# Attention row maxima: one product and one copy per query chunk, spread to the heads through a DRAM scratch, turned two key tiles sooner

## The chip, the cores and the metric

The kernel runs on the eight cores of one Trainium2 chip. Each core works on one image of the batch by itself, so no core waits for another. The time of an execution is the device time in microseconds (us) of the slowest core; three runs of the kernel before gave 954.47, 957.17 and 956.3 us, median 956.3.

## The reference, cut to what matters

The program is a similarity convolution, a conformer-like block and a mixture of experts over 3136 tokens of 64 channels (`T = 56 * 56`). The change lies in the attention of the block, which has 4 heads of 16 channels and a relative bias:

```python
scores = jnp.einsum('bhqd,bhkd->bhqk', q, k) * hd ** (-0.5)
...
attn = jax.nn.softmax(scores + bias[None], axis=-1)
o = jnp.einsum('bhqk,bhkd->bhqd', attn, v).transpose(0, 2, 1, 3).reshape(B, T, D)
```

The softmax needs, for every query and head, the maximum of the scores over all 3136 keys, subtracted before the exponential.

## The kernel before, in words

**Chunks and tiles.** The queries are cut into seven chunks, `AWIDTHS = [192, 384, 512, 512, 512, 512, 512]`, numbered i = 0 to 6. Inside a chunk there are `KT = 25` key tiles of 128 keys, j = 0 to 24. In a tile, TensorE (PE) makes the scores of each of the 4 heads (`pe_scores`, L1027, four products of 32 keys each), ScalarE (ACT) takes the exponential (`act_chunk`, L1065), and PE multiplies the exponentials of tile j - 3 by the values (`pe_values`, L997). Scores go to three PSUM banks in turn (`EXP_SLOTS = 3`), n = 4j + head counts them in a chunk.

**Two passes over the scores.** The maximum of a chunk must be known before its first exponential. So while chunk i is in work, PE also makes the scores of chunk i + 1 with queries on the partitions (`pe_max_step`, L735, two products of 448 keys a step), and VectorE (DVE) reduces each step to maxima (`dve_max_step`, L747). A full chunk has 56 such steps, chunk 1 has 42. Two bank pairs serve them. `steps_at` spreads them over the tiles: chunk i + 1 over the first `KT - TURN_TILES` tiles, and the first steps of chunk i + 2 (`ahead`) over the last `TURN_TILES` tiles.

**Order on PE.** `ORDER` gives the order within a tile: "01aV2bc3" is the scores of heads 0 and 1, the max steps of part a, the product with the values (V), the scores of head 2, the steps of parts b and c, the scores of head 3. In the last chunk it is "V0123", without steps. Engines run their own queues in order and meet at semaphores.

**The turn.** When all steps of chunk i + 1 are reduced, DVE makes the maxima (L755), scales them (L757) and splits them into a high and a low float16 column in `XM` (L759, L761), 32 columns per query tile and head with only two in use. At the end of tile 23, PE turns them into rows (`pe_max_rows`, L769): one product for each head and each 128 queries, 16 for a full chunk, into a fourth role of one of the three score banks. ACT then copies two rows for each head into rows `MROW` and `MROW + 1` of `QB` (`act_max_rows`, L780, four copies), ahead of its exponentials of tile 24. The scores of the next chunk subtract the maximum through these two extra rows of the contraction. `ROWS_N` is the count n at which the bank is taken; the scores of n = `ROWS_N + 2` wait for the four copies (`mq_ready`).

**SyncE (SP)** has nothing to do in this part; its DMA queue is idle from the scatter of the queries and keys (L943) to the gate rows of the experts (L1616, L1623).

Of the kernel before, what the change touches and what calls it, by code (L numbers as in the profile page):

```python
# [76 lines left out]
def build(nc, x, tables, trig, iota, sel, params, dw, w_conv, w_f1u, w_f1d, w_f2u, w_f2d,  # L77
          wqk, wv, wo, w_pw1, w_pw2, w_gate, b_gate, w_e1, w_e2, w_e3, out):
    with ExitStack() as ctx:
# [115 lines left out]
        qm_zeroed, qm_ready, lone_set, qp_ready = isem("qm_zeroed"), isem("qm_ready"), isem("lone_set"), isem("qp_ready")  # L195
        high_landed, low_landed = isem("high_landed"), isem("low_landed")
        st_ready, exp_ready, o_part, o_copied = [isem(n) for n in ("st_ready", "exp_ready", "o_part", "o_copied")]
        max_ready, mstep, mrow_ready, mq_ready = [isem(n) for n in ("max_ready", "mstep", "mrow_ready", "mq_ready")]
        max_read = [isem("max_read_even"), isem("max_read_odd")]
        den_ready, lden_ready, rden_ready, on_ready, proj_ready = [  # L200
# [549 lines left out]
        def dve_max_of_chunk(dve, m):  # L750
            n, steps = max_columns(m), steps_before(m + 1)
            for slot in range(2):

                dve.wait_ge(max_read[slot], 1 + (steps + 1 - slot) // 2)
            dve.tensor_reduce(mx[:, 0:n], pmx[:, 0:n, :], AX.X, ALU.max).then_inc(mstep, 1)  # L755
            dve.wait_ge(mstep, m * 4 + 1)
            dve.tensor_scalar(mx[:, 0:n], mx[:, 0:n], -1.0 / MSCALE, None, ALU.mult).then_inc(mstep, 1)  # L757
            dve.wait_ge(mstep, m * 4 + 2)
            dve.tensor_copy(XM[:, 0:n, 0], mx[:, 0:n]).then_inc(mstep, 1)  # L759
            dve.wait_ge(mstep, m * 4 + 3)  # L760
            dve.tensor_tensor(XM[:, 0:n, 1], mx[:, 0:n], XM[:, 0:n, 0], ALU.subtract).then_inc(mstep, 1)  # L761

        def pe_max_rows(pe, m, bank):

            pe.wait_ge(mstep, m * 4 + 4)
            for h in range(HEADS):
                out_rows = slice(32 * h, 32 * h + 32)
                for t in range(full_tiles(m)):
                    mm = pe.matmul(ps[out_rows, bank, ATILE * t:ATILE * (t + 1)], XM[:, max_column(m, t, h), :], ident16[:, :],  # L769
                                   start=True, stop=True)  # L770
                if half_tile(m):
                    half = slice(HTILE * (h % 2), HTILE * (h % 2 + 1))
                    mm = pe.matmul(ps[out_rows, bank, AWIDTHS[m] - HTILE:AWIDTHS[m]], XM[half, HEADS * full_tiles(m) + h // 2, :],
                                   ident16[half, half], start=True, stop=True)
            mm.then_inc(mrow_ready, 1)

        def act_max_rows(act, m, bank):
            act.wait_ge(mrow_ready, m + 1)
            for h in range(HEADS):
                act.activation(QB[MROW:MROW + 2, h, chunk(m)], ps[32 * h:32 * h + 2, bank, 0:AWIDTHS[m]], ACT.Copy).then_inc(mq_ready, 1)  # L780


        with nc.Block() as block:
            QKBANK, VBANK = [0, 1], [2, 7]
# [9 lines left out]
            def _(pe):  # L794
# [39 lines left out]
                                project_values(g)  # L834

                pe.wait_ge(qk_copied, 2 * NQC)
                pe_max_rows(pe, 0, QKBANK[0])

            @block.scalar
            def _(act):  # L840
# [129 lines left out]
        with nc.Block() as block:  # L970
# [2 lines left out]
            LAST = NAC - 1  # L973
            LAST_SLOTS = 7
            KEY_TILE = 32
            TURN_TILES = 4


            PARTS = "abc"
# [19 lines left out]
                mm.then_inc(o_part, 1)  # L999


            ROWS_N = HEADS * (KT - 1)

            def score_bank(i, n):

# [2 lines left out]
            def pe_scores(pe, i, j, h):  # L1008
                n = HEADS * j + h

                if n < EXP_SLOTS:
                    pe.wait_ge(exp_ready, i * NEXP + min(n + 2, EXP_SLOTS))
                elif i == LAST:
                    if n >= LAST_SLOTS:
                        pe.wait_ge(exp_ready, i * NEXP + (n + 1 + EXP_SLOTS - LAST_SLOTS))
                elif ROWS_N <= n < ROWS_N + EXP_SLOTS - 1:
                    pe.wait_ge(exp_ready, i * NEXP + (n + 2))
                elif n == ROWS_N + EXP_SLOTS - 1:

                    pe.wait_ge(mq_ready, i * HEADS + 2 * HEADS)  # L1020
                else:
                    pe.wait_ge(exp_ready, i * NEXP + (n + 1))
                if j == 0:
                    pe.wait_ge(mq_ready, i * HEADS + (h + 1))
                for q in range(128 // KEY_TILE):
                    keys = slice(key0(j) + KEY_TILE * q, key0(j) + KEY_TILE * (q + 1))
                    mm = pe.matmul(ps[KEY_TILE * q:KEY_TILE * (q + 1), score_bank(i, n), 0:AWIDTHS[i]], KB[0:MROW + 2, h, keys],  # L1027
# [11 lines left out]
            def pe_chunk(pe, i):  # L1039
                for j in range(KT):  # L1040
                    for what in ORDER[i]:
# [7 lines left out]
                            pe_values(pe, i, j - LAG)  # L1049
                        elif i:  # L1050
                            pe_values(pe, i - 1, KT + j - LAG)
                    if i < LAST and j == KT - 2:
                        pe.wait_ge(exp_ready, i * NEXP + (ROWS_N + 1))
                        pe_max_rows(pe, i + 1, ROWS_N % EXP_SLOTS)

            def act_chunk(act, i):
                for j in range(KT):
                    if j == KT - 1 and i < LAST:
                        act_max_rows(act, i + 1, ROWS_N % EXP_SLOTS)

                    act.wait_ge(o_part, i * KT + (j + 1))
                    for h in range(HEADS):
# [14 lines left out]
            def dve_copy(dve, i):  # L1077
                dve.wait_ge(o_part, i * KT + (KT + PV_SLOTS))
                dve.tensor_copy(OS[:, chunk(i)], ps[:, 7, 0:AWIDTHS[i]]).then_inc(o_copied, 1)  # L1079

            @block.tensor
            def _(pe):
# [672 lines left out]
```

## Time and profile before

| | |
|---|---|
| median of three runs | 956.3 us |
| the profiled execution, its own time | 954.11 us |
| its span on core 3, the slowest (the other cores 947.0 to 951.3) | 952.3 us |
| PE busy | 872.4 us (92%) |
| DVE busy | 697.0 us (73%) |
| ACT busy | 630.3 us (66%) |
| exponentials L1065, 700 | 333.4 us busy, 93.8 us idle ahead of them |
| max reductions L747, 343 | 356.3 us busy, 44.7 us idle ahead of them |
| copies of the rows L780, 28 | 587 ns median; others waited 11.9 and 7.2 us for them |

The profile is of one execution, so its times are summed against its own 954.11 us. A span runs from the first to the last instruction of a core. Attention runs from about 248 to 690 us of it. The busy time of PE is modelled from pipelined products and overstates how full the array is.

### The profile page before, as it was taken

What the parts mean: (1) busy time and instruction counts of PE and PEld (TensorE: products, weight loads), DVE (VectorE), ACT (ScalarE), POOL (GpSimd) and SP (SyncE); (2) the same over time, 40 slices, a digit from 0 to 9 for tenths busy, and PEclk for the clock granted to TensorE, in tenths of its full rate; (3) what the DMA queues carried; (4) which work ended last, traced back from release to release, by engine and by line L of the source; (5) the groups of instructions that cost most, each with busy time, mean ns of one, the idle gap of its engine ahead of it and who ended that gap; (6) DMA issues with size and microseconds to landing.
All of it is one profiled execution on the core that took longest, in us unless ns stands there. A gap on an engine that the chain in (4) does not pass through costs nothing. (4 is left out here: it accounts for less than half of the span.)

```text
span 952.3 us, 19456 instructions; the slowest of 8 cores (947.0 to 952.3 us)
## 1 busy us (share of the span) xinstructions
PE 872.4 (92%) x7944; PEld 326.4 (34%) x7944; DVE 697.0 (73%) x995; ACT 630.3 (66%) x1218; POOL 148.0 (16%) x136
## 2 busy tenths in 40 slices
PE   4999999888898998999999999999998998899997
PEld 3443443334333332222222222223244444333333
DVE  3678776567799998998998989940058748877775
ACT  3655655874346677788888888889965277544543
POOL 0599100018000000000000000000020001234443
PEclk9999999999799999999999999999999999999998
DMA  8000000005200000000000000000000000055434
GB/s 212 2 1 1 2 1 1 0 1 140 64 1 2 2 2 1 1 2 1 2 2 1 1 2 1 2 2 1 2 1 1 1 1 1 7 107 122 97 96 82
DMA packets 19160, 23.09 MB, mean 24 GB/s; under 512 B 9920, under 2 KB 16992, under 8 KB 18912
## 3 DMA queue, kind: packets, MB, share of 16 engines
q1 hardware_dynamic: 18272, 19.60, 9.3%
q0 software_dynamic: 512, 1.61, 0.6%
q8 instruction: 62, 1.02, 0.4%
q10 hardware_dynamic: 288, 0.66, 0.2%
q14 instruction: 26, 0.21, 0.1%
HBM read 16.06 MB, written 0.97 MB: 18 GB/s over the span
## 5 line engine op out<-in xcount | busy, mean ns | idle before, releaser
L1065 ACT ACTIVATE PR<-ps 128x512 f32<-128x512 f32 (+2 forms) x700 | 333.4, 630 | 93.8 <-PE ps L1027 90.8
L747 DVE TENSOR_REDUCE pmx<-ps 128x2 f32<-128x896 f32 x343 | 356.3, 1086 | 44.7 <-PE ps L735 41.8
L1027 PE MATMUL ps<-QB,KB 98*32 98x512 f16 (+2 forms) x2800 | 202.6, 360 | 13.9 <-ACT QB L780 7.2
L997 PE MATMUL ps<-PR,V 128*32 128x512 f32 (+2 forms) x1400 | 166.3, 549 | 1.1 <-ACT PR L1065 1.1
L458 DVE TENSOR_TENSOR PR<-PR 128x784 f32<-128x784 f32 x100 | 97.9, 1032 | 33.7 <-ACT PR L538 33.7
L1027 PEld LDWEIGHTS ps<-QB,KB 98*32 98x32 f16 x2800 | 62.3, 95 | 158.0 <-ACT PR L1065 102.2
L538 ACT ACTIVATE PR<-ps 128x784 f32<-128x784 f32 x100 | 75.9, 825 | 53.8 <-PE ps L413 53.3
L735 PE MATMUL ps<-G,hall 64*128 64x448 f16 x560 | 92.3, 360 | 11.9 <-DVE pmx L747 11.7
L1286 ACT ACTIVATE PR<-ps 128x448 f32<-128x448 f32 x112 | 60.8, 545 | 54.6 <-PE ps L1234 52.4
L1323 DVE TENSOR_TENSOR PR<-PR,ps 128x448 f32<-128x448 f32 x112 | 66.8, 620 | 24.3 <-ACT PR L1286 24.3
L1602 POOL TENSOR_SCALAR X<-X,par 128x392 f32<-128x392 f32 x4 | 5.1, 1286 | 452.6 <-POOLq L970 452.6
L432 PE MATMUL ps<-PR,V 128*64 128x392 f32 x400 | 73.5, 501 | 1.9 <-DVE PR L458 1.9
L1336 POOL TENSOR_TENSOR PR<-PR 128x448 f32<-128x448 f32 x48 | 54.6, 1138 | 89.1 <-DVE PR L1312 89.1
L735 PEld LDWEIGHTS ps<-G,hall 64*128 64x128 f16 x560 | 24.8, 93 | 115.1 <-DVE pmx L747 57.6
L1234 PE MATMUL ps<-XHL,e_hi 64*128 64x448 f16 x448 | 62.7, 352 | 0.4 <-DVE V L1463 0.4
L413 PE MATMUL ps<-XHL 64*128 64x392 f16 x600 | 57.6, 327 | 1.0 <-PEq L250 0.9
L1141 PE MATMUL ps<-PR,e 128*64 128x448 f32 x224 | 54.5, 564 | 4.3 <-DVE PR L1312 4.3
L1079 DVE COPY XHL<-ps 128x512 f32<-128x512 f32 (+2 forms) x7 | 4.3, 621 | 58.7 <-PE ps L997 58.7
L997 PEld LDWEIGHTS ps<-PR,V 128*32 128x32 f32 x1400 | 35.4, 110 | 28.5 <-ACT PR L1065 12.9
L1234 PE MATMUL ps<-XHL,e_lo 64*128 64x448 f16 x224 | 40.8, 349 | 0.0
L578 PE MATMUL ps<-QB,tab 128*128 128x392 f32 x80 | 35.1, 520 | 4.6 <-DVE QB L614 2.7
L413 PEld LDWEIGHTS ps<-XHL 64*128 64x128 f16 x600 | 26.1, 94 | 36.4 <-issue 20.6
(226 smaller groups left out, 846.7 us busy)
## 6 DMA issues: line engine op xcount, KB each, us to landing
KB<-gate_rows SPq DMA_DIRECT2D x96, 112.0 KB, 4.4
KB<-in_w_e SPq DMA_DIRECT2D x2, 512.0 KB, 7.9
QB<-Z SPq DMA_DIRECT2D x8, 112.0 KB, 2.5
KB<-G SPq DMA_DIRECT2D x8, 112.0 KB, 3.2
xt<-in_x SPq DMA_DIRECT2D x2, 392.0 KB, 6.4
out<-V SPq DMA_DIRECT2D x7, 112.0 KB, 5.1
QB<-Z SPq DMA_DIRECT2D x8, 84.0 KB, 3.3
KB<-G SPq DMA_DIRECT2D x8, 84.0 KB, 2.5
```

The source lines that it names most:

```text
L413: mm = pe.matmul(ps[:, 2 * s + h, 0:CH], XHL[rows, key_part, key0(j):key0(j) + 128], XHL[rows, part, ds(i * CH + HALF * h, CH)], start=(t ...
L432: mm = pe.matmul(ps[64 * h:64 * h + 64, 6 + i % 2, 0:CH], T0[:, k, :], SM[:, n % NSM, CH * h:CH * (h + 1)], start=(k == 0), stop=(k == KT ...
L458: dve.tensor_tensor(SM[:, n % NSM, :], r, r, ALU.mult).then_inc(simsq_ready, 1)
L538: act.activation(RL[:, n % RELU_SLOTS, :].rearrange("p (h n) -> p h n", h=2), ps[:, 2 * s:2 * s + 2, 0:CH], ACT.Relu).then_inc(relu_ready, 1)
L735: mm = pe.matmul(ps[:, bank + e, 0:QC], q, k, start=True, stop=True)
L747: dve.tensor_reduce(pmx[:, 2 * n:2 * n + 2, kc:kc + 1], ps[:, 3 + 2 * (g % 2):5 + 2 * (g % 2), 0:QC], AX.X, ALU.max).then_inc(max_read[g % ...
L997: mm = pe.matmul(ps[32 * h:32 * h + 32, 7, 0:w], V[:, k, 32 * h:32 * h + 32], PR[:, k % PV_SLOTS, h, 0:w], start=(k == 0), stop=(k == KT - 1))
L1027: mm = pe.matmul(ps[KEY_TILE * q:KEY_TILE * (q + 1), score_bank(i, n), 0:AWIDTHS[i]], KB[0:MROW + 2, h, keys], QB[0:MROW + 2, h, chunk(i)] ...
L1065: act.activation(PR[:, j % PV_SLOTS, h, 0:AWIDTHS[i]], ps[:, score_bank(i, n), 0:AWIDTHS[i]], ACT.Exp).then_inc(exp_ready, 1)
L1234: mm = pe.matmul(ps[:, 2 * s + k, 0:QC], w[rows, e, :], XHL[rows, part, ds(i * QC, QC)], start=(n == 0), stop=(n == len(terms) - 1))
L1286: act.activation(SL[:, e % NH, :], ps[:, 2 * hidden_slot(i, e), 0:QC], ACT.Silu).then_inc(gsilu_ready, 1)
L1323: dve.tensor_tensor(HB[:, e % NH, :], SL[:, e % NH, :], ps[:, 2 * hidden_slot(i, e) + 1, 0:QC], ALU.mult).then_inc(hid_ready, 1)
```

## The change

Only chunk 0 keeps the old way (`pe_first_rows`, `act_first_rows`). For chunks 1 to 6:

- DVE writes high and low parts side by side into `XR`, 128 x 2n, n = 16 (12 for chunk 1).
- PE turns all with one product (`pe_turn_rows`), giving 2n rows of 128.
- ACT keeps them with one copy into `RW` (`act_keep_rows`).
- SP writes `RW` to the DRAM scratch `max_rows`, waits for that to land, and reads it back with one transfer per head into the two rows of `QB` (`sp_spread_rows`). A head's first scores of the next chunk wait for its own landing.
- `ROWS_AT = KT - 3`: the turn stands after tile 21 instead of tile 23, and `TURN_TILES` is 5 instead of 4, so a chunk's max steps end with tile 19 instead of 20.

```diff
-            dve.tensor_copy(XM[:, 0:n, 0], mx[:, 0:n]).then_inc(mstep, 1)
+            high, low = (XR[:, 0:n], XR[:, n:2 * n]) if m else (XM[:, 0:n, 0], XM[:, 0:n, 1])
+            dve.tensor_copy(high, mx[:, 0:n]).then_inc(mstep, 1)
...
+        def pe_turn_rows(pe, m, bank):
+            n = max_columns(m)
+            pe.wait_ge(mstep, m * 4 + 4)
+            pe.matmul(ps[0:2 * n, bank, 0:ATILE], XR[:, 0:2 * n], ident16[:, :], start=True, stop=True).then_inc(mrow_ready, 1)
+
+        def act_keep_rows(act, m, bank):
+            n = max_columns(m)
+            act.wait_ge(mrow_ready, m + 1)
+            if m > 1:
+                act.wait_ge(rows_written, 16 * (m - 1))
+            act.activation(RW[0:2 * n, :], ps[0:2 * n, bank, 0:ATILE], ACT.Copy).then_inc(rows_kept, 1)
+
+        def sp_spread_rows(sp, m):
+            n = max_columns(m)
+            sp.wait_ge(rows_kept, m)
+            sp.dma_start(max_rows[m, 0:2 * n], RW[0:2 * n, :]).then_inc(rows_written, 16)
+            sp.wait_ge(rows_written, 16 * m)
+            kept = max_rows[m, 0:2 * n].rearrange("(r t h) q -> h r t q", r=2, h=HEADS)
+            for h in range(HEADS):
+                sp.dma_start(QB[MROW:MROW + 2, h, chunk(m)].rearrange("r (t q) -> r t q", q=ATILE), kept[max_column(m, 0, h)]).then_inc(rows_landed[h], 16)
...
-            TURN_TILES = 4
+            TURN_TILES = 5
...
-            ROWS_N = HEADS * (KT - 1)
+            ROWS_AT = KT - 3
+            ROWS_N = HEADS * ROWS_AT
...
-                    pe.wait_ge(mq_ready, i * HEADS + 2 * HEADS)
+                    pe.wait_ge(rows_kept, i + 1)
...
-                    pe.wait_ge(mq_ready, i * HEADS + (h + 1))
+                    if i:
+                        pe.wait_ge(rows_landed[h], 16 * i)
+                    else:
+                        pe.wait_ge(mq_ready, h + 1)
...
-                    if i < LAST and j == KT - 2:
+                    if i < LAST and j == ROWS_AT - 1:
...
-                        pe_max_rows(pe, i + 1, ROWS_N % EXP_SLOTS)
+                        pe_turn_rows(pe, i + 1, ROWS_N % EXP_SLOTS)
...
-                    if j == KT - 1 and i < LAST:
-                        act_max_rows(act, i + 1, ROWS_N % EXP_SLOTS)
+                    if j == ROWS_AT and i < LAST:
+                        act_keep_rows(act, i + 1, ROWS_N % EXP_SLOTS)
```

What stands on PE at the turn of chunk 3, before the change (L1027 scores, L735 a max step, L997 the values, L769 the turn):

```order
L1027 MATMUL ps<-QB,KB 32x512 [waits exp_ready]
L1027 MATMUL ps<-QB,KB 32x512 x3
L769 MATMUL ps<-ident,XM 32x128 [waits mstep,exp_ready]
L769 MATMUL ps<-ident,XM 32x128 x15
L1027 MATMUL ps<-QB,KB 32x512 [waits exp_ready]
L1027 MATMUL ps<-QB,KB 32x512 x3
L1027 MATMUL ps<-QB,KB 32x512 [waits exp_ready]
L1027 MATMUL ps<-QB,KB 32x512 x3
L997 MATMUL ps<-PR,V 32x512 [waits exp_ready]
L997 MATMUL ps<-PR,V 32x512 x3
L1027 MATMUL ps<-QB,KB 32x512 [waits mq_ready]
L1027 MATMUL ps<-QB,KB 32x512 x3
```

And on PE at the same turn after the change, now ahead of tile 22 (L1056 scores, L739 a max step, L1022 the values, L790 the turn):

```order
L1056 MATMUL ps<-QB,KB 32x512 [waits exp_ready]
L1056 MATMUL ps<-QB,KB 32x512 x3
L790 MATMUL ps<-ident,XR 32x128 [waits mstep,exp_ready]
L1056 MATMUL ps<-QB,KB 32x512 [waits exp_ready]
L1056 MATMUL ps<-QB,KB 32x512 x3
L1056 MATMUL ps<-QB,KB 32x512 [waits exp_ready]
L1056 MATMUL ps<-QB,KB 32x512 x3
L739 MATMUL ps<-G,hall 128x448 [waits max_read_odd]
L739 MATMUL ps<-G,hall 128x448
L1022 MATMUL ps<-PR,V 32x512 [waits exp_ready]
L1022 MATMUL ps<-PR,V 32x512 x3
L1056 MATMUL ps<-QB,KB 32x512 [waits rows_kept]
```

The sixteen products became one, the scores of head 2 wait for one copy instead of four, and a max step stands between the turn and the values, since tile 22 now carries steps in parts a and c.

On PE after the change, at the start of chunk 4 (the last step of chunk 3 and the first scores that need the landed rows):

```order
L739 MATMUL ps<-G,hall 128x448 [waits max_read_odd]
L739 MATMUL ps<-G,hall 128x448
L1056 MATMUL ps<-QB,KB 32x512 [waits exp_ready]
L1056 MATMUL ps<-QB,KB 32x512 x3
L1056 MATMUL ps<-QB,KB 32x512 [waits rows_landed_0,exp_ready]
L1056 MATMUL ps<-QB,KB 32x512 x3
L1056 MATMUL ps<-QB,KB 32x512 [waits rows_landed_1,exp_ready]
L1056 MATMUL ps<-QB,KB 32x512 x3
```

Three tiles of PE work, 22 to 24, now lie between the turn and the wait for head 0; before it was one tile, and the rows came straight from ACT.

## Rows read from the trace of the kernel before

**Rows 1.** Chunk 4: window, length, busy us of PE, PEld, DVE, ACT, POOL; clock.
```profile
510.00:555.00 45.00, 43.98 (x490) 12.30 (x486) 40.92 (x40) 36.69 (x69) 0.00 (x0) 1.00 0.01 2
```

**Rows 2.** Timeline of core 3, chunk 4: start, length, engine, line, operation, [idle before].
```profile
546.69 1.06 PE L997 MATMUL ps<-PR,V 128*32 128x512 f32 x8
549.29 1.06 PE L997 MATMUL ps<-PR,V 128*32 128x512 f32 x8
551.64 1.03 PE L997 MATMUL ps<-PR,V 128*32 128x512 f32 x8
554.67 1.07 PE L997 MATMUL ps<-PR,V 128*32 128x512 f32 x8
```

**Rows 3.** Timeline of core 3 at the turn between chunks 4 and 5.
```profile
562.00 1.03 PE L997 MATMUL ps<-PR,V 128*32 128x512 f32 x8
...
564.97 1.03 PE L997 MATMUL ps<-PR,V 128*32 128x512 f32 x8
...
566.86 0.43 PE L769 MATMUL ps<-ident,XM 128*32 128x128 f16 x16
...
567.71 2.42 ACT L780 ACTIVATE QB<-ps 2x512 f16<-2x512 f32 x4
...
567.96 1.03 PE L997 MATMUL ps<-PR,V 128*32 128x512 f32 x8
...
570.18 0.40 PE L1027 MATMUL ps<-QB,KB 98*32 98x512 f16 x4 [1.19 <-ACT QB L780]
...
572.50 1.03 PE L997 MATMUL ps<-PR,V 128*32 128x512 f32 x8
```

**Rows 4.** The copies of line L780, all chunks: duration ns min/median/max, forms.
```profile
L780 ACT ACTIVATE QB<-ps x28: 318/587/590, 246.0 to 636.8; 2x512 f16<-2x512 f32 x20, 2x192 f16<-2x192 f32 x4, 2x384 f16<-2x384 f32 x4
```

**Rows 5.** Timeline of core 3, chunk 1, and its turn.
```profile
329.83 0.82 PE L997 MATMUL ps<-PR,V 128*32 128x384 f32 x8
...
342.07 0.82 PE L997 MATMUL ps<-PR,V 128*32 128x384 f32 x8
...
361.89 0.82 PE L997 MATMUL ps<-PR,V 128*32 128x384 f32 x8
...
366.10 1.50 PE L997 MATMUL ps<-PR,V 128*32 128x384 f32 x8
```

**Rows 6.** Timeline of core 3, chunk 0, its turn and chunk 1's first values.
```profile
289.64 6.21 DVE L747 TENSOR_REDUCE pmx<-ps 128x2 f32<-128x896 f32 x6
...
299.41 0.34 PE L769 MATMUL ps<-ident,XM 128*32 128x128 f16 x12
...
299.99 2.00 ACT L780 ACTIVATE QB<-ps 2x384 f16<-2x384 f32 x4
...
302.64 1.09 DVE L747 TENSOR_REDUCE pmx<-ps 128x2 f32<-128x896 f32 x1 [0.88 <-PE ps L735]
...
303.40 0.50 PE L997 MATMUL ps<-PR,V 128*32 128x192 f32 x8
```

**Rows 7.** Timeline of core 3, last tiles of chunk 5 and start of chunk 6.
```profile
630.40 1.03 PE L997 MATMUL ps<-PR,V 128*32 128x512 f32 x8
...
632.58 1.03 PE L997 MATMUL ps<-PR,V 128*32 128x512 f32 x8
...
635.25 1.03 PE L997 MATMUL ps<-PR,V 128*32 128x512 f32 x8
...
638.32 1.03 PE L997 MATMUL ps<-PR,V 128*32 128x512 f32 x8
```

**Rows 8.** Window after the turn of chunk 1, core 3; columns as in rows 1.
```profile
364.00:368.00 4.00, 3.64 (x34) 0.96 (x36) 2.09 (x2) 2.87 (x7) 0.00 (x0) 0.76 0.00 0
```

**Rows 9.** Timeline of SP's queue: the gate rows' first write, then its first reads.
```profile
829.33 0.34 SPq L1616 DMA_DIRECT2D gate_rows<-QB  x1
830.91 5.54 SPq L1623 DMA_DIRECT2D KB<-gate_rows  x8
```

**Rows 10.** The 96 reads of the gate rows, L1623: issue to landing.
```profile
DMA to landing us min/median/max: 2.8/4.4/5.8
```

More of the change, by code:

```diff
@@ L160, in build @@
         QM = prf[:, 2 * FB * CH:2 * FB * CH + HEADS * AWIDTHS[0] // 2].bitcast(F16).rearrange("p (h n) -> p h n", h=HEADS)
+        XR = sb("XR", [ATILE, 2 * QT * HEADS], F16)
+        RW = sb("RW", [2 * QT * HEADS, ATILE], F16)
+        max_rows = nc.dram_tensor("max_rows", [NAC, 2 * QT * HEADS, ATILE], F16, kind="Internal").ap()
         XM = sb("XM", [ATILE, QT * HEADS, 32], F16)
@@ L197, in build @@
         st_ready, exp_ready, o_part, o_copied = [isem(n) for n in ("st_ready", "exp_ready", "o_part", "o_copied")]
+        rows_kept, rows_written, rows_landed = isem("rows_kept"), isem("rows_written"), [isem(f"rows_landed_{h}") for h in range(HEADS)]
         max_ready, mstep, mrow_ready, mq_ready = [isem(n) for n in ("max_ready", "mstep", "mrow_ready", "mq_ready")]
@@ L758, in dve_max_of_chunk, with pe_first_rows @@
             dve.wait_ge(mstep, m * 4 + 2)
-            dve.tensor_copy(XM[:, 0:n, 0], mx[:, 0:n]).then_inc(mstep, 1)
+            high, low = (XR[:, 0:n], XR[:, n:2 * n]) if m else (XM[:, 0:n, 0], XM[:, 0:n, 1])
+            dve.tensor_copy(high, mx[:, 0:n]).then_inc(mstep, 1)
             dve.wait_ge(mstep, m * 4 + 3)
-            dve.tensor_tensor(XM[:, 0:n, 1], mx[:, 0:n], XM[:, 0:n, 0], ALU.subtract).then_inc(mstep, 1)
-        def pe_max_rows(pe, m, bank):
+            dve.tensor_tensor(low, mx[:, 0:n], high, ALU.subtract).then_inc(mstep, 1)
+        def pe_first_rows(pe, bank, m=0):
             pe.wait_ge(mstep, m * 4 + 4)
@@ L775, in pe_max_rows, with act_first_rows @@
             mm.then_inc(mrow_ready, 1)
-        def act_max_rows(act, m, bank):
+        def act_first_rows(act, bank, m=0):
             act.wait_ge(mrow_ready, m + 1)
@@ L836, in _ @@
                 pe.wait_ge(qk_copied, 2 * NQC)
-                pe_max_rows(pe, 0, QKBANK[0])
+                pe_first_rows(pe, QKBANK[0])
             @block.scalar
@@ L884, in _ @@
                     copy_values(k)
-                act_max_rows(act, 0, QKBANK[0])
+                act_first_rows(act, QKBANK[0])
             @block.vector
@@ L1079, in dve_copy, with _ @@
                 dve.tensor_copy(OS[:, chunk(i)], ps[:, 7, 0:AWIDTHS[i]]).then_inc(o_copied, 1)
+            @block.sync
+            def _(sp):
+                for m in range(1, NAC):
+                    sp_spread_rows(sp, m)
             @block.tensor
```

## The prediction

> **What bounds the kernel now.** I looked first at busy time inside a chunk of 512 queries, away from its ends [rows 1]. In 45 us of chunk 4, PE is busy 43.98 us, DVE 40.92 and ACT 36.69. PE is first, DVE close behind, and ACT has a fifth of its time free. What ACT saves is worth time only where PE waits for ACT.
>
> Second, the timeline. I measure a tile from one product with the values (L997, "V" below) to the next, since there is one in every tile. Three lengths come back all through a chunk of 512 [rows 2]: 549.29 - 546.69 = 2.60 us, 551.64 - 549.29 = 2.35 (2.36 elsewhere) and 554.67 - 551.64 = 3.03. They go by the max steps that lie between the two V: three steps (b, c and the next a) give 3.03, two steps of which one is the next tile's a give 2.60, and b and c alone give 2.36.
>
> Third, the turn [rows 3]. Tile 22 to 23 takes 564.97 - 562.00 = 2.97 with b and c alone, 0.61 too long: DVE has put the maxima of L755 to L761 between its reductions. Tile 23 to 24, with the sixteen products at 566.86, takes 2.99, 0.63 too long. Tile 24 to the next chunk's tile 0 takes 572.50 - 567.96 = 4.54 instead of 2.36, 2.18 too long; there PE stood 1.19 us for the scores of head 2 until ACT's four copies (2.42 us from 567.71) were done, and then found ACT behind with its exponentials. The turn costs 0.63 + 2.18 = 2.81 us in a full chunk. The 0.61 belongs to DVE and stays.
>
> **The change, part by part.**
>
> *Old turn out.* -2.81 us in each of chunks 2, 3 and 4.
>
> *New turn in.* One product instead of sixteen. ACT's copy has 128 columns. The trace has 318 ns for 192 columns and 587 for 512 [rows 4], 0.84 ns a column, so about 0.26 us on a line through both; bounds 0.2 and 0.42, with 32 partitions instead of 2 taken as free, as an exponential of 128 partitions x 512 costs about what the copy of 2 x 512 does. The scores of head 2 in tile 22 wait for this copy. In the old turn the copies began 0.85 us after the first product (566.86 to 567.71) and V ended at 568.99; one copy begun at the same point would end at 568.0, before V does. So this wait should cost nothing. What stays is the loss of one of three banks for some 4 scores, with PE tied closer to ACT. I take +0.3 us a turn, between 0 (ACT's spare time hides it) and 0.63 (all that the old turn cost ahead of the wait).
>
> The Trainium skill, ScalarE: Activation LUTs, Rules for kernel authors, puts an ACTIVATE at about 0.3 us plus 0.83 ns an element. By that the copy would be an estimated 0.41 us, 0.15 above the line through the rows, and the sum at most 0.9 us less of a gain over six turns. The rows already lie below that rule at 512 columns (587 ns against its 725), so I stay with the rows.
>
> *Steps spread anew.* From `steps_at`, with 45 steps over 20 tiles and 11 over 5, a full chunk has 6 tile lengths of 3.03, 12 of 2.60 and 7 of 2.36, 65.90 us. Before (48 over 21, 8 over 4) it had 6, 9 and 10, 65.18. So +0.72.
>
> Per full chunk with a full one behind it: -2.81 + 0.72 + 0.3 = -1.79, in chunks 2, 3 and 4: -5.4.
>
> *Chunk 2 on core 3.* After the turn of chunk 1 the granted clock is 0.76 over 4 us [rows 8], a stretch at 1.2 GHz instead of 2.4; 0.24 x 4 = 0.96 us lost. Ahead of it stands the longest gap in that stretch, V to V 366.10 - 361.89 = 4.21 us [rows 5]. Without that stall I expect the clock to hold: -1.0, bounds -1.7 and 0.
>
> *Chunk 5.* Its last tiles carry no steps and run at ACT's pace, 632.58 - 630.40 = 2.18 [rows 7]. The turn adds 2.67 - 2.18 = 0.49 and, in the last one, the 1.19 of its wait for the copies: 1.7. New turn +0.35, since ACT is the bound there and the copy adds in full. With 45 steps in 20 tiles (5 x 10.59, the 10.59 being 3.03 + 2.60 + 2.60 + 2.36) and one more tile at 2.18 I get 55.13 us for 21 tiles, against 6 x 3.03 + 9 x 2.60 + 6 x 2.36 = 55.74: -0.6. Sum -1.95.
>
> *Chunk 0.* Here DVE is full: six reductions in 6.21 us without a gap [rows 6], 1.035 each. It gets two steps more, 8 instead of 6 of chunk 2: +2.07. It gets back the 0.88 it idled at the turn. +1.2.
>
> *Chunk 1.* Also DVE's; 59 steps instead of 58. It ran 366.10 - 303.40 = 62.70 [rows 5, 6]. Five tiles with 12 steps took 342.07 - 329.83 = 12.24 [rows 5]; the new order is four times these, 48.96, then five tiles of 2, 3, 2, 2 and 2 steps, which I put at 2.0 + 3.7 (three steps and DVE's maxima) + 2.2 + 2.2 + 2.3 = 12.4, and 0.3 for the turn: 61.6. -1.1.
>
> *The transfers.* They are new, and cost nothing only if the rows land in time. From the turn's product: the copy begins 0.85 us later [rows 3] (0.58 in chunk 0 [rows 6]) and takes 0.3; the write and the wait for it 830.91 - 829.33 = 1.58 [rows 9]; a read of the scratch 2.8 at the least, 4.4 in the middle and 5.8 at most, all for 112 KB [rows 10], while ours are 2 KB. I take 2.8, as the nearest. So head 0's row lands 5.5 us after the turn, 5.3 in chunk 0; the others follow an issue apart, 5.54 / 8 = 0.69 us each [rows 9]. Head 1 is the tightest, since its scores stand right behind head 0's. The cover is tiles 22, 23 and 24: with my tile lengths the scores of head 0 come 7.9 us after the turn in chunks 2 to 4, 6.9 in chunk 1, 8.5 in chunk 5 (where V comes first) and 5.9 in chunk 0. Margin 2.4, 1.4, 3.0 and 0.6 (0.1 for head 1). Cost 0, with 1 to 2 us over chunks 0 and 1 if the reads take 4.4.
>
> *DVE's rows.* `XR` is ready about where `XM` was: DVE needs 1 us for it, in tile 20, and the turn is two tiles later, some 3.7 us in chunk 0. No wait. SP has nothing else to do, and nothing is queued behind its waits. PE has all its later work queued behind the landing waits, ACT and DVE behind PE's: a late row stops all three.
>
> **The sum.** +1.2 - 1.1 - 5.4 - 1.0 - 1.95 = -8.2 us, all in attention. The profiled execution took 954.11 us, so 945.9. That execution is 2.2 below the median of the runs shown, so against 956.3 the forecast is 948.1, rounded 948.
>
> **The rivals.**
>
> *A smaller gain: the turn's delay is one of banks, not of copies* (0.10). The four copies' wait (1.19 a turn, six turns, 7.1) goes, but a stretch with two banks keeps 0.63 a turn and the 0.72 of the new pattern: 956.3 - 7.1 + 0.3 x 6 = 951. For it speaks that all three engines are nearly full; against it that PE's only marked waits at the turn are those for ACT.
>
> *The rows land late and eat much of it* (0.07). At the longest landing, 5.8, head 0's row lands 8.5 us after the turn (8.3 in chunk 0). Stalls 2.4 + 1.6 + 3 x 0.6 = 5.8: 954, no change. Against it: a 56th of the bytes and an idle queue.
>
> *Slower: the five transfers of a turn don't overlap* (0.04). One write and four reads in a row, 1.58 + 4 x 2.8 after a copy that is done at 1.15, put head 3 at 13.9. It is wanted 2.1 us behind head 0: at 8.0, 9.0, 3 x 10.0, and 9.3 in the last chunk. Stalls 5.9 + 4.9 + 3 x 3.9 + 4.6 = 27: 975. It decides for slower by 0.3% when the stalls pass 11 us in all, near 2 us a turn, when head 3 lands later than 11.3. Against it: the gate rows' reads are issued 0.69 apart, eight in 5.54 us, while each takes 4.4 [rows 9, 10]. The Trainium skill, DMA: Bandwidth & Descriptors, Rules for kernel authors, speaks against this part of the change: under 64 KB a transfer is mostly overhead. By that rule the five small ones should be one; by the rows the overhead lies under three tiles.
>
> *The clock falls more* (0.03). The new chunk 0 has more PE pauses for DVE; a further stretch at 1.2 GHz costs about 1 us, so three of them give 951.
>
> *Nothing shows* (0.02): DVE takes over as the bound in chunks 2 to 5. Against it: 56 steps at 1.05 and 2 us besides are 61 of 67 us.
>
> The forecast's own case has 0.74.
>
> **How the numbers follow.** The forecast runs from 945 (new turns free, clock held) to 951. The first rival, the clock's and the low part of the late rows' lie up to 952.5. Low end 944.5, high end 952.5 leaves out about 2 in 10. About 0.3%, 2.9 us, is what a measurement of this kernel can tell from no change. Faster than 953.4: the forecast, the first rival, the clock's and a part of the late rows', 0.88. Within: 0.08. Slower: 0.04.
>
> **What the profile after would show.** Right: V to V from one chunk's tile 0 to the next 66.8 us instead of 68.59; one row x1 at the turn instead of x16; an ACT copy near 0.26; no wait of PE over 0.3 us behind it; the last read landing ahead of the next chunk's scores; chunk 0 about 1 us longer. Wrong: idle time of PE at the first scores of a chunk, released by the reads; tiles 22 to 24 longer than 2.6; the clock at 1.2 GHz after a turn. The prediction fails above all if the reads take over 5 us or the two-bank stretch costs over 1 us.

## The result: 0.3% slower, where 0.9% faster was forecast

Five runs of the changed kernel took 956.62, 959.98, 960.09, 959.76 and 959.7 us, median 959.76, beside 956.3 before. The ratio is 1.0033, 95% interval 1.0021 to 1.0046. The forecast was 948.0 with a range of 944.5 to 952.5. Some executions of each kernel are disturbed and left out of all ratios.

The profiled execution (956.62 us) has its slowest core at 954.8 us, core 2. The page after, beside [rows 2, 3] and the table of before:

```profile
span 954.8 us, 19301 instructions; the slowest of 8 cores (951.7 to 954.8 us)
PE 881.6 (92%) x7858; PEld 328.6 (34%) x7858; DVE 699.0 (73%) x995; ACT 619.3 (65%) x1200; POOL 148.0 (15%) x136
PEclk9999999898759999999999999999999999999998
```

ACT is down by 11 us of work. PE ran 86 products fewer (7858 instead of 7944) and was busy 9 us longer: its products took longer each. The row of the clock says why. Slices 11 and 12, the start of attention, show 7 and 5 tenths; before, one slice had 7 and all others 9. (The two 8s ahead of them are two stretches of 6.8 us at 1.2 GHz, at 185 and 216 us; they took 3.4 us each before.)

Windows of 10 us of core 2 in chunk 0 (window, length, busy time and count of PE, PEld, DVE, ACT, POOL, granted clock, DMA). After:

```profile
250.00:260.00 10.00, 9.68 (x82) 3.00 (x78) 8.92 (x11) 3.76 (x14) 0.00 (x0) 0.50 0.01 2
260.00:270.00 10.00, 10.00 (x92) 2.78 (x84) 6.71 (x7) 3.31 (x12) 0.00 (x0) 0.50 0.00 0
270.00:280.00 10.00, 10.00 (x89) 2.89 (x86) 6.72 (x7) 3.31 (x12) 0.00 (x0) 0.50 0.01 2
280.00:290.00 10.00, 9.37 (x114) 3.56 (x113) 8.32 (x10) 4.27 (x16) 0.00 (x0) 0.81 0.01 2
```

And the same core before:

```profile
250.00:260.00 10.00, 9.70 (x84) 3.25 (x76) 8.22 (x9) 4.09 (x15) 0.00 (x0) 0.51 0.01 2
260.00:270.00 10.00, 9.29 (x140) 3.46 (x138) 9.93 (x10) 5.14 (x20) 0.00 (x0) 1.00 0.01 2
```

In both kernels the clock falls to 1.2 GHz at the pause in which chunk 0 begins. Before, it is back at 2.4 GHz 10.2 us later on seven cores and 13.7 us later on core 3. After, it stays down for 34.1 us on seven cores and 37.5 on core 7. At 1.2 GHz PE is busy 10.00 of 10 us and DVE, which bounded this chunk before (9.93), falls to 6.7.

What a tile then looks like, on core 2. The form of a tile is the number of its max steps in parts a, b and c; these are two tiles of the form 101. The columns are start, length, engine, line, operation, count, [idle before]; L1022 is V, L739 a max step, L1056 the scores:

```profile
262.54 0.87 PE L1022 MATMUL ps<-PR,V 128*32 128x192 f32 x8
...
263.18 0.39 PE L1056 MATMUL ps<-QB,KB 98*32 98x192 f16 x4
263.50 0.93 PE L739 MATMUL ps<-KB,QB 96*128 96x448 f16 x2
...
264.36 0.67 PE L1056 MATMUL ps<-QB,KB 98*32 98x192 f16 x12
...
264.96 0.93 PE L739 MATMUL ps<-KB,QB 96*128 96x448 f16 x2
265.81 0.87 PE L1022 MATMUL ps<-PR,V 128*32 128x192 f32 x8
265.92 1.09 DVE L751 TENSOR_REDUCE pmx<-ps 128x2 f32<-128x896 f32 x1 [0.37 <-PE ps L739]
```

V to V is 265.81 - 262.54 = 3.27 us, and six lengths in a row are like it (3.28), from tile 3 to tile 9. The two max steps stand apart, one behind the scores of head 2 and one ahead of V, and between them PE goes back to products of 32 columns.

Core 7, where the clock stayed down longest, has tiles with their two steps together in the same stretch at 1.2 GHz:

```profile
278.01 0.87 PE L1022 MATMUL ps<-PR,V 128*32 128x192 f32 x8
278.97 1.68 PE L739 MATMUL ps<-KB,QB 96*128 96x448 f16 x4
...
281.03 0.85 PE L1022 MATMUL ps<-PR,V 128*32 128x192 f32 x8
...
284.04 0.85 PE L1022 MATMUL ps<-PR,V 128*32 128x192 f32 x8
```

V to V is 3.02 and 3.01 us. The kernel before has such a tile on core 3 (V at 256.25 and 259.26), and all others like it, in all runs, take 3.00 to 3.02 us. So at 1.2 GHz the order is worth 0.27 us a tile. The clock is worth more: at 2.4 GHz these tiles take 2.00 and 2.12 us in turn in the kernel before.

The turn itself, chunk 4, beside [rows 3]:

```profile
565.28 1.03 PE L1022 MATMUL ps<-PR,V 128*32 128x512 f32 x8
...
567.26 0.36 PE L739 MATMUL ps<-G,hall 64*128 64x448 f16 x2 [0.43 <-DVE pmx L751]
...
567.78 0.22 PE L790 MATMUL ps<-ident,XR 128*32 128x128 f16 x1
...
568.50 0.25 ACT L797 ACTIVATE RW<-ps 32x128 f16<-32x128 f32 x1
...
568.66 0.40 PE L1056 MATMUL ps<-QB,KB 98*32 98x512 f16 x4 [0.43 <-ACT PR L1094]
...
568.78 0.31 SPq L802 DMA_DIRECT2D max_rows<-RW  x1
...
569.28 1.07 PE L1022 MATMUL ps<-PR,V 128*32 128x512 f32 x8
...
570.14 2.48 SPq L806 DMA_DIRECT2D QB<-max_rows  x4
```

The copy takes 0.25 us instead of 2.42, and nobody waited for it. V to V is 4.00 with three steps in it, 0.97 more than the usual 3.03: PE stood 0.43 us for DVE, which put the maxima between its reductions, and 0.43 us for an exponential, with one of the three banks taken. In the six turns PE waited for the landed rows only once on core 2, 0.45 us at the end of chunk 0, and at most once on any other core.

Chunk by chunk on core 2, from V of a chunk's tile 0 to that of the next (chunk 0 from its first scores), out of the two timelines (in the forecast, chunk 2 has another -1.0 on core 3 alone):

| chunk | before | after | change | forecast |
|---|---|---|---|---|
| 0 | 54.90 | 63.63 | +8.7 | +1.2 |
| 1 | 63.39 | 62.05 | -1.3 | -1.1 |
| 2 | 67.95 | 66.90 | -1.05 | -1.8 |
| 3 and 4 | 68.60 each | 67.53 each | -1.06 each | -1.8 each |
| 5 | 65.83 | 63.44 | -2.4 | -1.95 |
| from chunk 6 to the end | 312.07 | 313.89 | +1.8 | 0 |

The last row is the clock too: on cores 0, 2, 5 and 6 a stretch of 3.4 us at 1.2 GHz now comes at 724 to 728 us, long after attention. Before, core 3 alone had it, at 724.5.

Chunk 1 needs a word too. On core 2 its length before holds a stretch of 3.4 us at 1.2 GHz at 304.2 us, behind the turn of chunk 0. Seven cores had one there, all but core 3, and none has it after the change. The forecast was summed on core 3. There chunks 1 and 2 went from 62.70 and 69.22 us to 63.49 and 66.89, -1.5 together where -3.9 was forecast, since a stretch at 1.2 GHz still stands at the turn of chunk 1.

### The profile page after: what moved, and what is told of

Same layout as the page of the kernel before. It is cut to its first block and busy times, and to the rows that moved or that the text cites. A ratio compares the mean times of both kernels' runs of the same rounds, so it can differ in the third digit from the quotient of the medians.

```text
span 954.8 us, 19301 instructions; the slowest of 8 cores (951.7 to 954.8 us)
## 1 busy us (share of the span) xinstructions
PE 881.6 (92%) x7858; PEld 328.6 (34%) x7858; DVE 699.0 (73%) x995; ACT 619.3 (65%) x1200; POOL 148.0 (15%) x136
## 5 line engine op out<-in xcount | busy, mean ns | idle before, releaser
L1056 PE MATMUL ps<-QB,KB 98*32 98x512 f16 (+2 forms) x2800 | 203.1, 363 | 8.3 <-ACT PR L1094 4.6
L1022 PE MATMUL ps<-PR,V 128*32 128x512 f32 (+2 forms) x1400 | 168.4, 555 | 1.1 <-ACT PR L1094 1.1
L1056 PEld LDWEIGHTS ps<-QB,KB 98*32 98x32 f16 x2800 | 63.4, 96 | 148.4 <-ACT PR L1094 102.7
L739 PE MATMUL ps<-G,hall 64*128 64x448 f16 x560 | 94.0, 359 | 11.5 <-DVE pmx L751 11.4
L739 PEld LDWEIGHTS ps<-G,hall 64*128 64x128 f16 x560 | 25.4, 93 | 116.8 <-issue 60.7
L1022 PEld LDWEIGHTS ps<-PR,V 128*32 128x32 f32 x1400 | 33.9, 110 | 37.0 <-ACT PR L1094 22.9
```

The lines of the kernel that those rows point to most:

```text
L739: mm = pe.matmul(ps[:, bank + e, 0:QC], q, k, start=True, stop=True)
L1022: mm = pe.matmul(ps[32 * h:32 * h + 32, 7, 0:w], V[:, k, 32 * h:32 * h + 32], PR[:, k % PV_SLOTS, h, 0:w], start=(k == 0), stop=(k == KT - 1))
```

## The experiments

All kernels ran beside the kernel before; ratios are to it, with 95% intervals. "Clock" below is the length of the stretch at 1.2 GHz at the start of chunk 0, by the clock's records of the eight cores.

### 1. Only chunk 0's steps as before

```diff
-                return KT - TURN_TILES
+                return KT - (TURN_TILES if i else 4)
```

> The changed kernel, but the max steps of chunk 1 are spread over 21 tiles of chunk 0 again (parts b and c of every tile, 011), and 6 of chunk 2's follow in its last 4 tiles; everything else is as changed. Theory A (the clock: chunk 0's new step order, with a step in part a, makes its tiles slow at 1.2 GHz and the clock stays there 34 us instead of 10): the stretch at 1.2 GHz is back to 10 to 14 us, chunk 0 takes 54 to 55.5 us instead of 62.7, and the time is 7 to 8 us under the changed kernel's, ratio to before 0.994 to 0.996. Rival B (the loss in chunk 0 comes from the new turn or the transfers in it): chunk 0 stays above 60 us and the ratio at 1.002 to 1.005.

Ratio 0.9979 (0.9967 to 0.9991). The clock is back after 10.2 us on five cores and 13.7 to 17.1 on three, a little above the 14 expected; chunk 0 takes 54.7 to 56.8 us. Theory A holds for the clock and for chunk 0 (-7 to -9 us). The time moved by less than expected. The edit handed two steps to chunk 1 (61 instead of 59), which the expectation left out. Without any stretch at 1.2 GHz it went from 62.05 us (changed kernel, core 2) to 65.49 (this one, core 4), and on other cores to 66 and more. Two reductions are some 2.1 of these 3.4 us; the rest is not isolated.

### 2. Only the new spread, on the kernel before

```diff
-            TURN_TILES = 4
+            TURN_TILES = 5
```

> The kernel before with TURN_TILES 5 and nothing else: old turn, sixteen products, four copies, no transfers. Theory A: the clock stays at 1.2 GHz for some 34 us, chunk 0 takes 62 to 64 us, and each full chunk grows by 0.7 us: 8 + 3 us slower, ratio 1.008 to 1.013. Rival B (turn and transfers): no change in chunk 0 beyond two steps, +2 to +3 us in all, ratio 1.002 to 1.004.

Ratio 1.0112 (1.0094 to 1.013). Clock 34.1 us on seven cores, 37.5 on one; chunk 0 takes 64.5 to 66.2 us. No transfer and no new turn is needed for the loss. Chunk 0 is some 10 us of it on each core. On five cores the late stretches at 1.2 GHz are of 6.8 us (at 731 to 737 and 817 to 822 us), and the part from chunk 6 on takes 315.6 to 317.3 us instead of 312.1 to 312.3. The full chunks grew by 0.06 us (68.65), not 0.7. The lengths of chunk 4 say where the 0.72 of the step lengths was won back: 0.28 where DVE makes its maxima (0.33 too long instead of 0.61), and 0.40 in the last length (4.14 instead of 4.54). Why the stall there shrinks, no run isolates. That part of theory A was wrong.

### 3. The old spread everywhere, the new turn kept

```diff
-            TURN_TILES = 5
+            TURN_TILES = 4
```

> The changed kernel with TURN_TILES 4 in every chunk: the turn stays ahead of tile 22, the steps end with tile 20 as before. Theory A with the tile lengths of the prediction: chunk 0 as before (54 to 55 us), each full chunk 0.7 us under that of the changed kernel (66.8 instead of 67.5), ratio 0.990 to 0.994. Rival (the maxima now come too close ahead of the turn, one tile): PE waits for DVE at the turn in each chunk, by 0.5 us or more, and the full chunks don't get shorter than 67.5.

Ratio 0.9897 (0.988 to 0.9914), at the lower end of what was expected. Clock 10.2 to 13.7 us, chunk 0 54.2 to 55.7, full chunks 66.45. The maxima now come just ahead of the turn, and PE does wait for DVE there, as the rival said, in five of the six turns: 1.16 us in chunk 0 and 0.33 in chunks 3 and 4, here chunk 4 on core 4:

```profile
556.67 0.22 PE L790 MATMUL ps<-ident,XR 128*32 128x128 f16 x1 [0.33 <-DVE XR L766]
```

But in the full chunks that is under the rival's 0.5 us, and they got 1.08 us shorter all the same. Of the changed kernel's two edits to the schedule, the earlier turn was right and the earlier end of the steps cost it all that it won.

### 4. Is it the number of steps or their place?

```diff
+                if i == 0 and j < turn(i):
+                    cuts = [2 * j, 2 * j, 2 * j + 1, 2 * j + 2] if j < turn(i) - 1 else [2 * j, 2 * j, 2 * j + 2, end]
+                    return m, range(cuts[part], cuts[part + 1])
```

> The changed kernel; in chunk 0 the 42 steps still end with tile 19, but stand as in the kernel before, one in part b and one in part c, and the last tile of the 20 has two in each (022). It tells the place of the steps from their number in time. Theory A1 (a step in part a, apart from the others, is what makes tiles long at 1.2 GHz): 1.2 GHz for 10 to 14 us, chunk 0 within 1.5 us of 55.5, ratio 0.994 to 0.997. Theory A2 (42 steps in 20 tiles instead of 21 is what keeps the clock low, wherever they stand): 30 us or more at 1.2 GHz, chunk 0 above 60 us.

Ratio 0.9937 (0.9922 to 0.9952). The 42 steps still end with tile 19, and the clock is back after 10.2 to 17.1 us. Chunk 0 takes 55.5 to 56.7 us on seven cores, as expected, and 58.1 on the one with 17.1. One window of core 6:

```profile
260.00:270.00 10.00, 9.26 (x136) 3.54 (x134) 9.26 (x10) 4.55 (x19) 0.00 (x0) 0.97 0.01 2
```

It is the place (A1), not the number (A2). The number alone could hardly have done it: `steps_at` gives tiles 0 to 8 of chunk 0 two steps each in both kernels, and in the changed one the clock was still down behind them.

### 5. The changed kernel with one string changed for chunk 0

```diff
-            ORDER = ["01aV2bc3" for w in AWIDTHS[:-1]] + ["V0123"]
+            ORDER = ["01V2abc3"] + ["01aV2bc3" for w in AWIDTHS[1:-1]] + ["V0123"]
```

> The changed kernel as it is, TURN_TILES 5, but in chunk 0 alone the order is 01V2abc3. Steps per tile and the part they belong to stay; only the step of part a is no longer apart from the others. Theory A1 (a step apart from the others makes a tile long at 1.2 GHz, and the clock stays there as long as such tiles follow): tiles 101 now have b-c neighbours and behave as 011 ones: 10 to 17 us at 1.2 GHz, chunk 0 54.5 to 57 us instead of 63.6, ratio 0.993 to 0.997. Rival (it is the spread as such, or the count of steps): 30 us or more at 1.2 GHz, chunk 0 above 60 us, ratio above 1.001.

Ratio 0.994 (0.9924 to 0.9955). Clock 10.2 us on six cores, 13.7 on two; chunk 0 55.6 to 56.6 us; chunks 2 to 5 as in the changed kernel to 0.02 us. Steps per tile and per part are those of the changed kernel; only part a now stands beside part b. That string is worth 9.6 us of median time, 959.7 to 950.1, and 0.9% by the two ratios.

### 6. Three such tiles in the kernel before

```diff
+                if i == 0 and 3 <= j < 6:
+                    cuts = [2 * j, 2 * j + 1, 2 * j + 1, 2 * j + 2]
+                    return m, range(cuts[part], cuts[part + 1])
```

> The kernel before with one edit: in chunk 0, tiles 3, 4 and 5 carry their two steps in parts a and c (101) instead of b and c. A dose test of the clock. Theory A1 (the clock stays at 1.2 GHz while such tiles run, and rises once the paired ones follow): 1.2 GHz lasts 10 us longer, 20 to 24 us instead of 10 to 14, chunk 0 grows by some 3 us (three tiles at 3.28 instead of 2.1, and more tiles of 2.7), ratio 1.002 to 1.005. Rival 1 (three tiles change nothing: only the whole run of them matters): 10 to 14 us, ratio 1.000 to 1.001. Rival 2 (it locks in: once kept down it stays down for the chunk): 30 us or more, ratio above 1.006.

Ratio 1.0062 (1.0041 to 1.0082). Clock 20.5 us on six cores, 23.9 on two, as A1 said; chunk 0 58.3 to 59.7 us. It is above the expected ratio (1.005). Chunk 0 grew by 3.4 to 4.7 us, and later stretches at 1.2 GHz moved too: the two slowest cores got two more of 3.4 us each, at 372 and 440 us. Core 5:

```profile
250.00:260.00 10.00, 9.47 (x78) 3.07 (x82) 8.77 (x15) 3.76 (x14) 0.00 (x0) 0.50 0.01 2
260.00:270.00 10.00, 10.00 (x96) 3.11 (x89) 6.23 (x6) 3.65 (x13) 0.00 (x0) 0.50 0.00 0
270.00:280.00 10.00, 9.69 (x115) 3.51 (x113) 8.70 (x9) 4.20 (x16) 0.00 (x0) 0.80 0.01 2
```

With three such tiles the clock stays down 10 us longer, with seven (tiles 3 to 9 of the changed kernel) 24 us longer: it goes with the run of these tiles and does not lock in.

### 7. The turn late again, with the transfers

```diff
-            TURN_TILES = 5
+            TURN_TILES = 4
...
-            ROWS_AT = KT - 3
+            ROWS_AT = KT - 1
```

> One product, one copy and the transfers as changed, but the turn stands after tile 23 again and TURN_TILES is 4: only one tile of cover for the transfers. It measures what the two tiles are worth. In the changed kernel the reads are issued 2.4 us after the turn's product; if they need 1.5 to 2.8 us, head 0's row lands 3.9 to 5.2 us after it, against a cover near 2.5: PE waits 1.4 to 2.7 us for the transfers at the start of each of six chunks. Against the same kernel with the turn two tiles sooner (old_spread_all, full chunks 66.45) the full chunks take 67.8 to 69.2, ratio to before 0.997 to 1.004. Rival (the early turn is worth nothing, the transfers are done within a tile): full chunks stay at 66.5 and the ratio at 0.990.

Ratio 1.0064 (1.0043 to 1.0085), worse than expected in time. Full chunks took 68.0 to 68.3 us, inside the expectation; the rest goes with the clock. It fell for 6.8 to 10.2 us at the end of chunk 0 (3.4 on seven cores before) and again after chunk 1 on six cores, behind PE's wait for the rows, and more often late in the kernel: from chunk 6 on the cores took 314.2 to 319.2 us, where seven took 312.1 to 312.3 before. This run measures the transfers, on core 1:

```profile
571.01 0.22 PE L790 MATMUL ps<-ident,XR 128*32 128x128 f16 x1
...
571.73 0.25 ACT L797 ACTIVATE RW<-ps 32x128 f16<-32x128 f32 x1
...
573.38 2.48 SPq L806 DMA_DIRECT2D QB<-max_rows  x4
...
575.47 0.94 PE L1056 MATMUL ps<-QB,KB 98*32 98x512 f16 x8 [1.29 <-DMA QB<-max_rows]
```

Head 0's rows are there 575.47 - 571.01 = 4.5 us after the turn's product, 2.1 us after the read is issued. One tile doesn't cover that, three do, but for the 0.45 us at the end of chunk 0.

### 8. The turn sooner, with the old products and copies

```diff
-            ROWS_N = HEADS * (KT - 1)
+            ROWS_AT = KT - 3
+            ROWS_N = HEADS * ROWS_AT
```

> The kernel before with only the turn's place changed: sixteen products and four copies, after tile 21 instead of 23, TURN_TILES 4, no transfers. It parts what the one copy brings from what the place brings. Theory E (the stall at the turn is the four copies': PE waits for them wherever they stand): PE still waits 1 us or more at each turn, full chunks 68.0 to 68.9, ratio 0.997 to 1.002. Rival (the place alone brings the gain, since the next chunk's start is no longer behind the copies): full chunks 66.4 to 67.4, ratio 0.990 to 0.994.

Ratio 1.0045 (1.002 to 1.0069), just above what theory E expected. Full chunks 68.43, PE again waited for the copies at every turn (1.26 us in chunk 4), and once more for the maxima (0.41). So neither half of the change brings much alone, beside 68.59 before: one copy with the turn late gives 68.0 to 68.3, four copies with the turn sooner 68.43, both together 66.45. The first of these also holds PE's wait for the rows, so it does not show what one copy would bring without the transfers.

### 9. The banks in unbroken rotation

On top of experiment 3:

```diff
-                return n % LAST_SLOTS if i == LAST else (n + (n >= ROWS_N)) % EXP_SLOTS
+                return n % LAST_SLOTS if i == LAST else (n + (n >= ROWS_N) + 2 * i) % EXP_SLOTS
...
-                    pe.wait_ge(exp_ready, i * NEXP + min(n + 2, EXP_SLOTS))
+                    pe.wait_ge(exp_ready, i * NEXP + (n + 1))
...
-                        pe_turn_rows(pe, i + 1, ROWS_N % EXP_SLOTS)
+                        pe_turn_rows(pe, i + 1, (ROWS_N + 2 * i) % EXP_SLOTS)
...
-                        act_keep_rows(act, i + 1, ROWS_N % EXP_SLOTS)
+                        act_keep_rows(act, i + 1, (ROWS_N + 2 * i) % EXP_SLOTS)
```

> old_spread_all with the three score banks taken in one unbroken rotation over the chunks, the turn's place counted in, so that a chunk's first scores wait for the exponential three before and not two. Theory C (of the turn's remaining cost, 0.64 us is paid at each chunk's start, where the last tile takes 2.99 us instead of 2.36 since PE is tied one exponential closer to ACT): the last tile takes 2.4 to 2.6 us, full chunks 65.8 to 66.1 instead of 66.45, 2 to 3 us less in all, ratio 0.986 to 0.989. Rival (the 0.64 comes from the new chunk's work itself, whatever the banks): full chunks stay at 66.4 and the ratio at 0.990.

Ratio 0.9861 (0.9843 to 0.988), 943.5 us, the best of all. The turn takes one bank out of turn, and the old code made up for it at each chunk's start. V of tile 24 to V of the next chunk, on core 4. Experiment 3's kernel:

```profile
561.96 1.03 PE L1022 MATMUL ps<-PR,V 128*32 128x512 f32 x8
...
564.72 0.40 PE L1056 MATMUL ps<-QB,KB 98*32 98x512 f16 x4 [0.41 <-ACT PR L1094]
564.95 1.03 PE L1022 MATMUL ps<-PR,V 128*32 128x512 f32 x8
```

The same core with the rotation unbroken:

```profile
559.86 1.03 PE L1022 MATMUL ps<-PR,V 128*32 128x512 f32 x8
...
562.19 1.03 PE L1022 MATMUL ps<-PR,V 128*32 128x512 f32 x8
```

2.99 us becomes 2.33, and full chunks 65.77. Theory C holds.

### 10. Part a beside b in every chunk

```diff
-            ORDER = ["01aV2bc3" for w in AWIDTHS[:-1]] + ["V0123"]
+            ORDER = ["01V2abc3" for w in AWIDTHS[:-1]] + ["V0123"]
```

> old_spread_all with the order 01V2abc3 in chunks 0 to 5: part a's step stands directly ahead of b and c instead of between the scores of head 1 and V. Theory D (each group of max steps between the 32-column products costs PE about 0.24 us at full clock, once a group: 2.60 us against 2.36 for two steps): the tiles with two steps go to 2.36; those with three have a wait for DVE's second bank pair and take 2.8 to 3.1; full chunks 64.5 to 65.5, ratio 0.978 to 0.986. Rival (DVE is fed in bursts and idles, so that it becomes the bound): full chunks 66.5 or more.

Ratio 1.0022 (1.0012 to 1.0031). The first half of theory D came true: all tiles with two steps take 2.32 to 2.36 us, none 2.60. The tiles with three take 3.69 instead of 3.03, more than expected, as PE waits a whole reduction (1.00 us) for the third step's banks:

```profile
521.07 1.03 PE L1022 MATMUL ps<-PR,V 128*32 128x512 f32 x8
...
523.80 0.36 PE L739 MATMUL ps<-G,hall 64*128 64x448 f16 x2 [1.00 <-DVE pmx L751]
...
524.75 1.03 PE L1022 MATMUL ps<-PR,V 128*32 128x512 f32 x8
...
527.08 1.03 PE L1022 MATMUL ps<-PR,V 128*32 128x512 f32 x8
```

Full chunks 68.95: 2.5 us longer than in experiment 3.

### 11. The third step only in a

On top of experiment 9, every tile has a step in b and one in c, and an extra one goes to part a:

```diff
+                tile, tiles = k // len(PARTS), of // len(PARTS)
+                extra = end - first - 2 * tiles
+                if extra >= 0:
+                    start = first + 2 * tile + tile * extra // tiles
+                    lead = (tile + 1) * extra // tiles - tile * extra // tiles
+                    cuts = [start, start + lead, start + lead + 1, start + lead + 2]
+                    return m, range(cuts[part], cuts[part + 1])
```

> banks_go_on with the same number of max steps in the same stretches of tiles, but every tile has one step in b and one in c, and the tiles that must take a third have it in a (011 and 111 alone, no 101 or 110). Theory D (a group of steps apart from the others costs PE 0.24 us at full clock: two steps as b and c 2.36, as c and the next a 2.60; three as b, c, a 3.03): a full chunk has 6 lengths of 3.03 and 19 of 2.36, 63.0, and up to 0.6 for DVE's maxima: 63.0 to 63.9 instead of 65.8; four to five chunks, 8 to 11 us, ratio 0.975 to 0.980. Rival (DVE, at 56 x 1.05 + 2 = 61 us a chunk, binds sooner than its sum says, since the tiles with three steps are followed by a full pair): lengths of 2.36 turn into 2.6 and the chunk stays above 65, ratio 0.984 or more.

Ratio 0.9876 (0.9855 to 0.9897). The 2.60 are gone, but the tile behind each 3.03 takes 2.65, since DVE is behind by then: full chunks 65.76, the same as in experiment 9. The rival was right. DVE on core 4:

```profile
522.91 5.16 DVE L751 TENSOR_REDUCE pmx<-ps 128x2 f32<-128x896 f32 x5 [0.27 <-PE ps L739]
528.60 2.09 DVE L751 TENSOR_REDUCE pmx<-ps 128x2 f32<-128x896 f32 x2 [0.53 <-PE ps L739]
```

In a run of 3 + 2 steps DVE takes 5.16 us for its five reductions and then stands 0.53 until PE's next products are there, 5.69 in all. That is the 3.03 + 2.65 of the two tiles, and PE's saving has nowhere to go.

## Why the prediction was wrong, point by point

**The step that failed** is the change's item "Chunk 0", +1.2 us. It took DVE's pace, 1.035 us a reduction, from a stretch at full clock [rows 6] and let the new places of the steps cost nothing. At 2.4 GHz that is right: after the clock is back, tiles 101 and 110 of chunk 0 take 2.00 us in the changed kernel, DVE's pace. But chunk 0 begins at 1.2 GHz, and there PE is the bound: 3.28 us for a tile with its two steps apart, 3.01 with them together. The 0.27 us is the small part. As long as tiles of the first sort follow one another, the clock does not come back (experiments 1, 2, 4, 5, 6), and every tile until then takes some 1 us more than at full clock. Chunk 0 came out 8.7 us longer. An estimate from these lengths puts some 6.6 us of it down to the clock (seven tiles at 3.01 us instead of the mean of 2.00 and 2.12) and 1.6 to the order itself (six times 0.27). I had priced the 0.24 us that a lone step costs in the full chunks (2.60 against 2.36), and had seen the clock at half in this very chunk, and did not put the two together.

**The rival "the clock falls more"** had the right quantity and the wrong place, price and chance. It had 1 us a stretch, three of them, 0.03. What came was one stretch, 24 us longer, worth about 8 with the order's part. It came from the order of the steps. The rival had spoken of more pauses of PE, but from 260 to 280 us, at 1.2 GHz, PE was busy 20.00 us of 20.

**Old turn out.** Forecast -2.81 us and +0.3 for the new one, -2.5 in a full chunk. With the spread unchanged (experiment 3) it was 68.59 - 66.45 = -2.14. The term that was mis-sized is what stays: 2.81 - 2.14 = 0.67 instead of 0.3, just above its upper bound of 0.63. It lay not in the two-bank stretch where I put it but at the next chunk's start, a wait of a rotation that the turn had shifted. Experiment 9 took it away: 68.59 - 65.77 = -2.82, the 2.81 of the working. In the changed kernel itself more stays, 0.97 at the turn and 0.67 at the next chunk's start, less the 0.61 that is DVE's: 1.03. There the two-bank stretch does cost, 0.43 us of wait for an exponential. The prediction had named tiles over 2.6 us behind the turn as a sign that it was wrong.

**New turn.** One product and a copy of 0.25 us, where the line through [rows 4] gave 0.26. Right. By the Trainium skill, ScalarE: Activation LUTs, Rules for kernel authors, the copy would be an estimated 0.41 us; the page gives that rule for an ACTIVATE with its bias as a pointer operand, and this copy names no bias. The measured 0.25 us is below it.

**Steps spread anew.** +0.72 forecast. The changed kernel's full chunks are 67.53 against 66.45 with the old spread, +1.08; with the old turn it was +0.06 (experiment 2). The step lengths are as read, but the price depends on what stands at the turn, which a sum of lengths didn't see: with the new turn the stretch across it is 0.97 too long instead of 0.67, and with the old one it shrinks.

**Chunk 2 on core 3, -1.0 for the clock.** Before, core 3 alone had a stretch at 1.2 GHz after the turn of chunk 1, at 366.1 us. After the change core 3 still has it, at 368.1, and cores 1 and 4 have one there that they did not have before (369.0 and 365.9). PE's wait for the copies is gone, and the stretch is not: the -1.0 did not come. That the wait caused it before is not shown either.

**Chunk 5 and chunk 1.** Chunk 5 gave -2.4 against -1.95, right in kind. In chunk 1 the -1.3 of core 2 against -1.1 is in part luck: the length before held a stretch at 1.2 GHz that the working, read on core 3, did not have. On core 3 chunk 1 grew by 0.8 us, with the stretch of 368.1 us in it. Core 2's 62.05 us, without any such stretch, is near the 61.6 of the working.

**The transfers.** 4.5 us from product to rows against 5.5 forecast, and with three tiles of cover one wait of 0.2 to 0.5 us in six turns on five cores, none on three. It stands at the end of chunk 0, where the margin was put at 0.6 and the write took 2.3 us instead of 1.58. The rivals of late rows and of transfers one after another both fell.

Without the clock in chunk 0 the forecast's sum was not far off: the changed kernel with one string changed took 950.1 us (experiment 5), against 948. That is in part luck, since terms missed both ways: the turn and the spread gave 1.06 us a full chunk instead of 1.79, and chunk 5 gave more than forecast.

**What stays open.** The runs show that the place of a lone max step decides when the clock comes back, with the count unchanged. They do not show why; PE was busy 10.00 of 10 us while it stayed down. That a lone step costs PE 0.24 us at full clock and 0.27 at 1.2 GHz is shown; what PE does in that time is not. The Trainium skill, TensorEngine Tiling (Array Packing), Key Properties, says that a change of tiling mode drains TensorE. A lone step is two more changes between 32-column and full-width products, so the trace fits that, but no run here takes the modes apart from the order.

## What to carry to other kernels

Price a new order at the clock that its first tiles will run at, not only at the clock of the steady part: an order that is free where another engine is the bound can be what keeps TensorE slow where it is not. Keep products of one shape together, but no more of them than the banks that their reader frees. And a part of a change that brings little alone (one copy, or an earlier turn) can be worth 2 us a chunk beside the other; try them together and then undo the rest. Last, read such lengths on more than one core: the slowest core of one profile can have stretches at 1.2 GHz that the others lack, and lack some that they have.

## What the runs showed of the hardware

- At 1.2 GHz the same two products of 448 columns take 0.93 us by the trace instead of 0.55 (the changed kernel at 2.4 GHz, core 2), and a tile of chunk 0 takes 3.28 us or 3.01, by order alone:

```profile
291.13 0.55 PE L739 MATMUL ps<-KB,QB 96*128 96x448 f16 x2
```

- The granted clock stayed at 1.2 GHz for 10.2 us with no tile of the slow order (up to 17.1 on single cores), 20.5 with three (23.9 at most) and 34.1 with seven (37.5 at most).
- A write of 8 KB to DRAM and a read of 2 KB back, with the waits of the issuing queue: 1.36 us from the write's issue to the read's (568.78 to 570.14), 2.1 us from that to the first product that uses it. In chunk 0 and chunk 5 the write took longer, 2.3 and 3.2 us by the same two rows.
- The reads of 2 KB are issued 0.62 us apart (2.48 us for four), little less than those of 112 KB, 0.69 apart [rows 9].
- Stretches of 3.4 and 6.8 us at 1.2 GHz come and go late in the kernel, most of them at 679 to 822 us, between kernels whose later part is the same. From chunk 6 to the end, a core took from 311.1 us (changed kernel, core 1, without one) to 315.8 (experiment 2, with two of 6.8 us).
